# Late residual rows through three buffers, and layer norm and residual one step later on GpSimd

**Trace summary.** The page is one execution under the profiler, slowest core; times in us unless marked ns, Lnnn a source line. Parts: engine busy times, 40 slices in busy tenths (PEclk is TensorE's granted clock), DMA queues, the critical chain, the costliest instruction groups (busy, mean ns, idle before and its releaser), DMA issues.

```text
span 2421.2 us, 57873 instructions
## 1 busy us (share of the span) xinstructions
PE 2243.6 (93%) x21300; PEld 1998.7 (83%) x21300; DVE 1611.9 (67%) x4247; ACT 1502.1 (62%) x4302; POOL 1577.1 (65%) x1885
## 2 busy tenths in 40 slices
PE   5999899979979979988997997977999999999999
PEld 4888788878868878877886886857898988989897
DVE  3788678867868768866886876875555455555553
ACT  2777668767857768776786776873444444444443
POOL 6667766767666766676666766626766666766663
PEclk9999999989989989999998998998999999999999
DMA  5555555655555565555565565546665565656561
GB/s 157 124 130 123 157 141 128 159 127 137 149 145 122 136 173 123 123 154 143 132 155 133 132 150 147 114 118 207 220 218 189 198 208 185 218 177 215 182 213 57
DMA packets 349914, 376.46 MB, mean 155 GB/s; under 512 B 169662, under 2 KB 235326, under 8 KB 347584
## 3 DMA queue, kind: packets, MB, share of 16 engines
q1 hardware_dynamic: 327616, 322.52, 48.9%
q0 software_dynamic: 22016, 50.24, 6.1%
HBM read 196.50 MB, written 88.23 MB: 118 GB/s over the span
## 4 chain that ended last, share of the span: by engine, by line
PE 67%; DVE 9%; POOL 7%; SPq 6%; issue 5%; DMA 4%; ACT 1%; POOLq 0%; DVEq 0%
PE p_proj L312 11%; PE p_turn L548 9%; PE p_score L548 9%; PE p_turn L401 8%; PE p_proj L570 7%; PE p_score L387 5%; PE p_proj L322 5%; SPq L1373 4%; PE p_att L422 4%; DVE prob L924 4%; PE p_att L570 4%; POOL xn L1177 2%; PE p_misc L521 2%; DMA late<-sum_rows 2%; POOL ao L1240 1%
## 5 line engine op out<-in xcount | busy, mean ns | idle before, releaser
L924 DVE CUSTOM_DVE_ANT_0 prob<-p_score,mask 128x384 f32<-128x384 f32 x768 | 578.6, 832 | 161.7 <-PE p_score L387 158.5
L667 ACT ACTIVATE prob<-prob,neg_max 128x384 f32<-128x384 f32 (+1 forms) x1024 | 595.2, 582 | 16.7
L387 PE MATMUL p_score<-ks,qn 96*128 96x384 f32 (+1 forms) x1024 | 345.1, 395 | 112.5 <-DMA ks<-ks 77.6
L401 PE MATMUL p_turn<-ident,prob 128*128 128x128 f32 x2816 | 432.7, 278 | 4.6 <-ACT prob L667 4.3
L312 PE MATMUL p_proj<-xt,wt 128*128 128x256 f32 x3072 | 395.6, 283 | 8.2 <-DVE xt L842 6.1
L312 PEld LDWEIGHTS p_proj<-xt,wt 128*128 128x128 f32 x3072 | 385.9, 191 | 16.0 <-issue 16.0
L401 PEld LDWEIGHTS p_turn<-ident,prob 128*128 128x128 f32 x2816 | 333.5, 142 | 32.8 <-issue 6.3
L681 ACT ACTIVATE probT<-p_turn 128x512 f32<-128x512 f32 x448 | 262.8, 587 | 135.3 <-PE p_turn L401 134.9
L387 PEld LDWEIGHTS p_score<-ks,qn 96*128 96x128 f32 x1024 | 173.3, 195 | 169.5 <-DVE row_max L924 70.6
L1198 POOL CAST stage<-stage 128x256 fp32r<-128x256 f32 x256 | 101.8, 398 | 311.0 <-ACT stage L636 309.3
L1211 POOL CAST qn<-q_land 96x1024 fp32r<-96x1024 f32 x128 | 255.1, 1994 | 0.0
(11 more groups left out here) (136 smaller groups left out, 4066.8 us busy)
## 6 DMA issues: line engine op xcount, KB each, us to landing
q_land<-stage SPq DMA_DIRECT2D x512, 64.0 KB, 2.0
ks<-stage SPq DMA_DIRECT2D x512, 64.0 KB, 2.3
wraw<-in_L_ffn_w_gate SPq DMA_DIRECT2D x32, 1024.0 KB, 5.7
wraw<-in_L_ffn_w_up SPq DMA_DIRECT2D x32, 1024.0 KB, 6.5
wraw<-in_L_ffn_w_down SPq DMA_DIRECT2D x32, 1024.0 KB, 5.1
res<-in_L_attn_x SPq DMA_DIRECT2D x64, 256.0 KB, 3.0
sum_rows<-res SPq DMA_DIRECT2D x64, 256.0 KB, 3.2
xn_rows<-xn SPq DMA_DIRECT2D x64, 256.0 KB, 3.1
```

The costliest lines, as they stand in the source:

```text
L387: e.matmul(p_score[:, g % 2, 0:CH * nj * TT], qn[:, row + T * TT:row + (T + 1) * TT, :].rearrange("p t c -> p (t c)"), ks[q % 2][:, :, row ...
L401: m = e.transpose(p_turn[:, n % 2, g * P:(g + 1) * P], prob[:, (s * QH + g) % SR, jj * P:(jj + 1) * P], ident[:])
L667: a = e.activation(prob[:, slot, 0:wd], prob[:, slot, 0:wd], ACT.Exp, bias=neg_max[:, par, T, g:g + 1], scale=SCALE, accum_out=row_sum[:, ...
L924: e.tensor_tensor_reduce(prob[:, slot, 0:CH * wd].rearrange("p (t c) -> p c t", c=CH), p_score[:, g % 2, 0:CH * wd].rearrange("p (c t) -> ...
```

**Timings so far.**

| what | value |
|---|---|
| time, median of 3 | 2427.45 us (2426.09 to 2427.8) |
| the profiled execution's own time | 2422.94 us |
| its span | 2421.2 us |
| TensorE busy | 2243.6 us, 93% of the span |
| VectorE busy | 1611.9 us, 67% |
| GpSimd busy | 1577.1 us, 65% |
| ScalarE busy | 1502.1 us, 62% |
| GpSimd adds of late rows (L1240) | 59 recorded, median 1.284 us |
| store of a residual block to `sum_rows`, issue to landing | 3.2 us |
| part of the chain that ended last: PE, DVE, POOL, SyncE's queue, DMA | 67%, 9%, 7%, 6%, 4% |

**Computes.**

```python
xn = layernorm(x)                      # x: 8 x 1024 x 512, float32
# attention: 16 heads of 32, q k v = xn @ W.T + b
mask = (j >= i - 128) & (j < i + 128)
scores = where(mask, q @ k.T, 0.0) / sqrt(32)
att = softmax(scores) @ v              # keys outside the band count with score 0
# feed-forward: 32 experts, top 1, capacity 320
slot = top1 * C + pos                  # place of the token in its expert, if accepted
y = (silu(buf @ w_gate) * (buf @ w_up)) @ w_down
ffn = xn + where(accepted, y[slot] * gate, 0.0)
out = x + att + ffn
```

**Patch.** The block of late rows gets three buffers of its own, used in turn by all batches. The steps of the adds are given by a table (steps 6, 7 of a batch's last round and 0, 1, 2, 3, 6, 7 of the next; for the last batch eight steps in a row), each load is issued two steps ahead of its add, and each store one step after it. In GpSimd's program the two layer norms of a round move from steps 4 and 5 to 5 and 6, the first residual from 6 to 7 and the second from 7 to step 0 of the following round; their stores on SyncE move with the residuals, the second now just ahead of the input loads of that step.

```diff
--- before.py
+++ after.py
@@ -52,7 +52,7 @@
     XR = 2
     PR = 8
     SR = 8
-    LR = 1 + TPQ
+    LR = 3
     NR = -(-CAP // P)
     RW = 4
     RS = 4
@@ -83,33 +83,15 @@
         turned_count[s_, jj_] = moved[jj_ == 1]
 
 
-    ready_at = {}
+
+    late_add_at, late_load_at = {}, {}
     for b_ in range(B):
         for t_ in range(NT):
-            last_q = b_ * QB + QB - 1
-            ready_at[b_ * NT + t_] = last_q * NT + 5 if t_ < 4 else (last_q + 1) * NT + 1
-    late_load_at, late_add_at = {}, {}
-    ready, staged, n_ready, step_no = [], [], 0, 0
-    while n_ready < NTOK or ready or staged or step_no < NS + 3:
-        ahead_ = LR if step_no >= NS else 1
-        if staged and len(staged) >= (ahead_ if ready else 1):
-            late_add_at[step_no] = staged.pop(0)
-        if ready:
-            late_load_at[step_no] = ready.pop(0)
-            staged.append(late_load_at[step_no])
-        while n_ready < NTOK and ready_at[n_ready] == step_no:
-            ready.append(n_ready)
-            n_ready += 1
-        step_no += 1
-    LAST_STEP = step_no
-    late_slot = {tt: (tt % LR if tt // NT == B - 1 else 0) for tt in range(NTOK)}
-    late_uses = {}
-    slot_uses, slot_prev = [0] * LR, [0] * LR
-    for tt_ in range(NTOK):
-        r_ = late_slot[tt_]
-        slot_uses[r_] += 1
-        late_uses[tt_] = (slot_uses[r_], slot_prev[r_])
-        slot_prev[r_] = tt_ + 1
+            after = (6, 7, 8, 9, 10, 11, 14, 15)[t_] if b_ < B - 1 else 6 + t_
+            late_add_at[(b_ * QB + QB - 1) * NT + after] = b_ * NT + t_
+    for step_, tt_ in late_add_at.items():
+        late_load_at[step_ - 2] = tt_
+    LAST_STEP = max(late_add_at) + 2
 
     with ExitStack() as ctx:
         def sem(name):
@@ -192,9 +174,8 @@
         far_rows = sb1("far_rows", [2 * NT, 2, P], F32R)
         far_pick_r = sb1("far_pick_r", [2 * NT, NT], F32R)
         ao = sb1("ao", [P, NT, E])
-        late = sb1("late", [P, E])
+        late = sb1("late", [P, LR, E])
         stage_v = sb1("stage_v", [P, TPQ, E])
-        late_place = [late[:], stage_v[:, 0, :], stage_v[:, 1, :]]
         raw_qkv = [vn[:].rearrange("p a t c -> p (a t c)"), ao[:, 0:4, :].rearrange("p t e -> p (t e)"),
                    ao[:, 4:8, :].rearrange("p t e -> p (t e)")]
         tab_rows = q_land[0:NX, :, :].bitcast(F32).rearrange("n c t -> n (c t)")[:, 0:2 * CAP]
@@ -1234,10 +1215,10 @@
                 if s not in late_add_at:
                     return
                 tt = late_add_at[s]
-                r, t = late_slot[tt], tt % NT
-                w.wait_ge(s_late[r], 16 * late_uses[tt][0])
+                r, t = tt % LR, tt % NT
+                w.wait_ge(s_late[r], 16 * (tt // LR + 1))
                 w.wait_ge(s_norm, 8 * (tt // NT) * QB + 8 * (QB - 1) + (4 if t < 4 else 8))
-                e.tensor_tensor(ao[:, t, :], ao[:, t, :], late_place[r], ALU.add).then_inc(s_resdone, 1)
+                e.tensor_tensor(ao[:, t, :], ao[:, t, :], late[:, r, :], ALU.add).then_inc(s_resdone, 1)
 
             def step(s):
                 q, T = divmod(s, NT)
@@ -1254,10 +1235,12 @@
                 if q + 2 < NQ:
                     if T == 3:
                         newton_steps(q + 2)
-                    if T in (4, 5):
-                        layer_norm((q + 2) * TPQ + T - 4)
-                    if T in (6, 7):
-                        residual((q + 2) * TPQ + T - 6)
+                    if T in (5, 6):
+                        layer_norm((q + 2) * TPQ + T - 5)
+                    if T == 7:
+                        residual((q + 2) * TPQ)
+                if T == 0 and 0 < q < NQ - 1:
+                    residual((q + 1) * TPQ + 1)
                 if T == 1 and 0 < q <= NQ or T == 5 and q < NQ:
                     normalize(s - 2)
                 late_add(s)
@@ -1402,12 +1385,10 @@
                 if s not in late_load_at:
                     return
                 tt = late_load_at[s]
-                r = late_slot[tt]
+                r = tt % LR
                 w.wait_ge(s_sum[tt % XR], 16 * (tt // XR + 1))
-                w.wait_ge(s_resdone, late_uses[tt][1])
-                if r:
-                    w.wait_ge(s_vst, 16 * NQ)
-                e.dma_start(late_place[r], sum_rows[tt * P:(tt + 1) * P, :]).then_inc(s_late[r], 16)
+                w.wait_ge(s_resdone, tt - LR + 1)
+                e.dma_start(late[:, r, :], sum_rows[tt * P:(tt + 1) * P, :]).then_inc(s_late[r], 16)
 
             def late_store(s):
                 if s not in late_add_at:
@@ -1434,12 +1415,14 @@
                         move(q + 1, 1, 1)
                     if T == 6:
                         store_v(q + 1)
-                if T in (6, 7) and q + 2 < NQ:
-                    norm_out((q + 2) * TPQ + T - 6)
+                if T == 7 and q + 2 < NQ:
+                    norm_out((q + 2) * TPQ)
+                if T == 0 and 0 < q < NQ - 1:
+                    norm_out((q + 1) * TPQ + 1)
                 if T == 0 and 0 < q < NQ - 2:
                     for tt in range((q + 2) * TPQ, (q + 3) * TPQ):
                         load_x(tt)
-                late_store(s)
+                late_store(s - 1)
                 late_load(s)
 
             def load_w(i):
```

**Estimate beforehand.** The prediction took TensorE as the limit in ordinary rounds, and late-row waits on a single buffer as the loss at batch boundaries. Its sum was 2427 - 92 + 14 - 5 + 22 = 2366 us, between 2330 and 2404.

**After the run.** Faster: a run takes 0.7% less time than it did.

| | before | after |
|---|---|---|
| median of 7 | 2427.8 us (2423.43 to 2431.17) | 2411.35 us (2404.41 to 2417.19) |
| ratio | | 0.993, 95% interval 0.9912 to 0.9947 |
| span of the profiled execution | 2421.2 us | 2406.4 us |
| VectorE busy | 1611.9 us | 1676.4 us |
| GpSimd busy | 1577.1 us | 1574.6 us |

The account below looks back on a forecast made before the run.

Parts of the forecast that it names:

- What the buffers gain: At the seven batch boundaries: 13.1 us lost at each to waits for late rows would go, 92 us in all.
- what stays at the boundaries: At each batch boundary: 2 us put back for SyncE, which issues 16 more transfers, 14 us in all.
- the end of attention: At the end of attention, where adds and loads also alternate: 5 us taken off.
- What the moves cost: In 29 rounds: moved layer norms, residuals and stores would cost 0.75 us each, 22 us in all, most being slack.
- SyncE's wait: In step 0, the second input load waits 3.2 us for the residual's store to land; q moves about 3 us later.
- a late layer norm: On GpSimd, the moved second layer norm would end just when TensorE wants it; no separate size given.
- The strongest way to the other side: A 3 us stall lengthens 29 rounds and boundaries keep half their loss: +41, so 2468 us; slower was given 0.08.

**Why the direction was right and the size wrong.**

The main cause: by moving a layer norm behind a cast of q on GpSimd, the change made a small VectorE instruction (`den`, 16 elements per partition), which computes softmax denominators from two SBUF operands, wait for that cast in 25 of 30 rounds (it took 1.47 us or more in each). It rose from 0.43 to about 2.4 us in ordinary rounds. With the layer norm put back ahead of the cast, and nothing else, the changed kernel went from 2411.35 to 2354.47 us, so this one order costs 57 us of the 84 that the three buffers gain (54, if the 3 us are allowed for by which the kernel before differed between the two occasions). What TensorE waited for VectorE's `row_max` rose from 19.2 to 59.5 us with the change, and fell back to 21.6 with the order.

- What the buffers gain: right. The forecast was 92 us, less 14 for what stays at the boundaries, plus 5 at the end of attention, 83 in all. With the three buffers alone the kernel took 2341.12 us against 2424.62, 83.5 less. GpSimd's wait for late rows fell from 84.0 to 3.4 us there, and a round with a batch boundary from 60.6 to 49.2 us. That it came out to a microsecond was partly luck: a boundary lost 14.9 us and not the 13.1 of the forecast, and kept 3.5 of them and not 2.
- What the moves cost: this term failed. The forecast was "0.75 us on each of 29 rounds, 22 us"; it measured 70.2 us, the changed kernel against the buffers alone (2411.35 - 2341.12), about 2.4 a round. What it left out was a VectorE instruction waiting for GpSimd; it had priced SyncE's wait and a late layer norm. With 70 in place of 22 the sum comes to 2414 us, and 2411 was measured; since the 70 is itself a difference to that time, the agreement says only that the other terms hold.
- Inside that term, the wait that was foreseen (SyncE must see the second residual's store land before it loads the next input, so q moves late) was over-weighted, if anything. With that residual and its store put back into step 7 the kernel took 2400.57 us, 8 to 11 less, and ScalarE's waits for q transfers fell from 32.4 us to 0.6. In the ordinary round around 1184 us of the changed kernel ScalarE did not wait for them at all: part of it is slack.
- What was not seen: the forecast asked of the moved layer norm only when TensorE needs its result. It did not ask what VectorE would be doing beside GpSimd's new order. The trace of the kernel before had the answer. `den` was issued while GpSimd's second scatter (an indirect DMA into the slot table) ran, and in the one round that has the scatter but no layer norm, so that the cast came right behind the scatter, `den` took 2.47 us, 2 us more than the 0.43 of its neighbours. An estimate from these rows, 2 us in each of 29 rounds, would have been 58 us.
- That the second SBUF operand is what makes it wait is shown by two probes with GpSimd's program untouched (timing alone, their denominators are not the right ones). With the first of the two small sums taking an operand from PSUM, it ran in 0.164 us and the second was held instead (1193 ns on average), 2389.31 us in all. With both doing so, neither was held, while the cast ran beside them, and the kernel took 2355.94 us, the same as with the order put back.
- The strongest way to the other side was to be a SyncE stall that lengthens every round by 3 us while boundaries keep half their loss. Ordinary rounds did get nearly that much longer (2.5 us by the median, 2.8 by the mean), but by VectorE's wait, and the boundaries kept 4.5 of 15 us.

The Trainium skill, page "SBUF — State Buffer", section "Who interferes with whom", says that a VectorE instruction with two SBUF inputs contends with a GpSimd instruction that reads SBUF, and that one with at most one SBUF input, outside the 2-port perf modes (a `tensor_tensor` has none), does not. For the cast the runs agree on both counts: 2.42 us with two SBUF inputs, 0.17 with one. The section "Summary: rules for kernel authors" of the same page has the second of the two to issue block fully until the first has finished. The layer norm does not bear that out: it also reads SBUF, and the second sum, which started inside it, took 0.17 or 0.18 us in all but one of the rounds of the kernel before, and 0.17 or 0.64 in the changed one. Why the cast holds VectorE and the layer norm hardly does stays open. Neither a change of type nor a longer run is needed to hold VectorE: an add of late rows on GpSimd, float32 throughout, of the layer norm's 128x512 elements and only 1.28 us long, held the second sum to its own end in the kernel before (VectorE, then GpSimd):

```profile
458.07 1.21 DVE L948 TENSOR_TENSOR den<-den,row_sum 128x16 f32<-128x16 f32 x1
```

```profile
457.96 1.28 POOL L1240 TENSOR_TENSOR ao<-ao,late 128x512 f32<-128x512 f32 x1 [3.50 <-DMA late<-sum_rows]
```

3.5 us stay lost at each boundary with the buffers alone (49.2 against 45.7). TensorE is idle for 2.4 us of such a round against 0.6 in the others, and busy 46.8 us against 45.1; in five of the seven its granted clock fell for a stretch to the lower level (1.2 GHz). GpSimd waits 30.1 us there in seven waits (46.0 in the changed kernel) for the store of the last late rows before it may write the next batch's; whether these are on the path was not tried.

**What to carry to other kernels.**

Before an instruction is moved on GpSimd, look at what VectorE runs beside its new place, above all small instructions with two SBUF operands on the critical path: here 0.2 us of work became 2.4 us in most of 30 rounds, though both engines had idle time. Look in the trace before the change for a place where the two already meet: here one round did, and showed the price. When a gain comes out too small, compare the lengths of the rounds that were not to change, and then the mean duration of each unchanged instruction: a mean that went from 335 to 1042 ns names the culprit. Two neighbours swapped on GpSimd are then a cheap test and may be the cure; an operand taken from PSUM is a test too, if every small instruction behind the first gets one.

**What was not expected of the hardware.**

A held VectorE instruction is recorded as busy, not as idle: the 64 first products for `den` count 66.7 us busy in the changed kernel and 21.4 in the kernel before, with the same work, so a busy share can hide a wait. The wait moves along: with an operand from PSUM the first small product ran free, and the next instruction, with two SBUF inputs, took 2.17 us in a round where it had taken 0.64 in the changed kernel. And a `den` that came while GpSimd was still in the scatter, before the cast had begun, was held through to the cast's end: 1171.16 to 1173.58, where the cast ran from 1171.45 to 1173.44.
